# Transposed maxima in a score bank, second projections among the scores, and another order of weight tiles and FFN rounds

**Trace summary.** One profiled execution on the slowest core, in us unless ns is written; L12 is line 12 of the kernel. 1 busy time (PEld: TensorE's weight loads), 2 busy tenths in 40 slices (PEclk: granted clock), 3 DMA queues, 4 the chain that ended last, 5 costly groups with the idle time before them and its releaser, 6 DMA issues.

```text
span 230.2 us, 3351 instructions; the slowest of 8 cores (222.7 to 230.2 us)
## 1 busy us (share of the span) xinstructions
PE 203.8 (89%) x1364; PEld 103.3 (45%) x1364; DVE 112.1 (49%) x194; ACT 88.0 (38%) x128; POOL 92.3 (40%) x72
## 2 busy tenths in 40 slices
PE   8869998668599999999999979879898968999994
PEld 3458755546353344643333323232224254565772
DVE  2999153360564548685988835842113014222332
ACT  2870502202141143353466543455454563222420
POOL 0690193977999089997500014032026200000000
PEclk9999999997999999976999977975589999999999
DMA  4999999898181800000000000000000000000002
GB/s 84 295 301 333 330 263 264 219 293 283 79 238 41 271 1 0 0 1 1 0 4 1 1 0 4 1 0 3 0 0 3 0 3 0 3 0 0 1 3 91
DMA packets 8016, 19.66 MB, mean 85 GB/s; under 512 B 1856, under 2 KB 3392, under 8 KB 7360
## 3 DMA queue, kind: packets, MB, share of 16 engines
q1 hardware_dynamic: 4160, 10.81, 14.8%
q0 software_dynamic: 1872, 7.34, 10.8%
q10 hardware_dynamic: 1968, 1.29, 2.7%
HBM read 18.85 MB, written 0.52 MB: 84 GB/s over the span
## 4 chain that ended last, share of the span: by engine, by line
PE 73%; DVE 15%; ACT 7%; issue 3%; DMA 1%; ACTq 0%
PE psum L1042 8%; PE psum L895 8%; PE psum L788 5%; PE psum L1030 4%; PE psum L1108 4%; PE psum L1012 4%; DVE h L619 4%; DVE max L723 4%; PE psum L1074 3%; PE psum L1095 3%; PE psum L1109 3%; PE psum L1110 3%; PE psum L798 3%; PE psum L830 3%; PE psum L951 3%
## 5 line engine op out<-in xcount | busy, mean ns | idle before, releaser
L723 DVE TENSOR_REDUCE max<-psum 128x1 f32<-128x512 f32 x64 | 40.3, 680 | 7.1 <-PE psum L1012 6.6
L1012 PE MATMUL psum<-k,q 52*128 52x512 f32 x64 | 23.5, 566 | 3.7 <-DVE max L723 2.8
L450 POOL CAST wd_late<-full_late 128x1024 fp32r<-128x1024 f32 x4 | 4.1, 1037 | 52.4 <-DVE full_late L644 52.4
L561 ACT ACTIVATE probs<-psum 128x1024 f32<-128x1024 f32 x16 | 16.4, 1024 | 18.3 <-PE psum L1030 18.3
L1042 PE MATMUL psum<-probs,v 128*32 128x512 f32 x64 | 21.4, 755 | 1.2 <-ACT probs_odd L561 1.1
L895 PE MATMUL psum<-wd_basis,powers 64*128 64x512 f32 x64 | 21.0, 752 | 1.5 <-ACT probs L561 0.9
L420 POOL TENSOR_TENSOR chunk<-chunk 128x2048 f32<-128x2048 f32 x4 | 18.2, 4555 | 8.9 <-DVE o L700 6.2
L561 ACT ACTIVATE probs_odd<-psum 128x1024 f32<-128x1024 f32 x16 | 16.3, 1025 | 14.0 <-PE psum L1030 14.0
L1042 PE MATMUL psum<-probs_odd,v 128*32 128x512 f32 x64 | 21.5, 756 | 0.0
L1030 PE MATMUL psum<-q,k 54*128 54x512 f32 x64 | 17.9, 551 | 0.8 <-ACT probs_odd L561 0.4
L644 DVE COPY_PREDICATED full_late<-seg_words,psum 128x512 f32<-128x512 uint8 x8 | 5.9, 734 | 22.9 <-ACT full_late L507 22.9
(11 more groups left out here) (135 smaller groups left out, 364.0 us busy)
## 6 DMA issues: line engine op xcount, KB each, us to landing
chunk<-in_gu_points POOLq DMA_DIRECT2D x8, 512.0 KB, 7.3
qkv_w<-in_qkv_wT SPq DMA_DIRECT2D x4, 512.0 KB, 9.8
chunk<-in_gu_basis POOLq DMA_DIRECT2D x4, 512.0 KB, 5.7
qkv_w<-in_qkv_wT SPq DMA_DIRECT2D x1, 1024.0 KB, 17.0
v<-in_wd_points SPq DMA_DIRECT2D x1, 1024.0 KB, 18.8
z_table<-in_wd_coefs SPq DMA_DIRECT2D x1, 1024.0 KB, 21.7
powers<-in_wd_powers SPq DMA_DIRECT2D x1, 1024.0 KB, 23.7
out_w<-in_out_wT SPq DMA_DIRECT2D x1, 1024.0 KB, 31.9
```

The lines of the kernel that those rows point to most:

```text
L561: nc.scalar.activation(odd_probs(kt) if m % 2 else even_probs(kt), psum[:, bank:bank + 2, :], ACT.Exp)\
L723: nc.vector.reduce_max(max2[:, m, e, t:t + 1], psum[:, bank, :], AX_X).then_inc(S["ring_read"], 1)
L1012: nc.tensor.matmul(psum[:, ring_bank(("score", s)), :], r(q2[rows, m, t * P:(t + 1) * P]), r(k2[rows, m, :]), start=True, stop=True).then_ ...
```

**Starting point.**

| | before |
| --- | --- |
| time, median of 3 runs | 230.36 us (230.13 to 230.73) |
| profiled execution: its time | 232.05 us |
| profiled execution: span of the slowest core, and of all | 230.2 us, 222.7 to 230.2 us |
| its mean granted TensorE clock, and that of all cores | 0.926, 0.926 to 0.970 |
| busy: TensorE, VectorE, ScalarE, GpSimd | 89%, 49%, 38%, 40% |

**Task.**

```python
# x: (8, 256, 512); cond_2048: (8, 512); everything in float32
x = x + attn(conv(x, cond))          # causal depthwise conv of 8 taps; 16 heads of 32, ALiBi, causal, output projection
x = x + ffn(attn2(x, mask=cond))     # attention over 512 positions, 16 heads of 16, multiplicative key mask

def ffn(y):                          # the weights are splines through few control points
    gate_w, up_w = spline(gate_cp), spline(up_cp)      # 2048 x 512
    down_w = spline(down_cp)                           # 512 x 2048
    return (silu(y @ gate_w.T) * (y @ up_w.T)) @ down_w.T
```

**Change tried.**

- The transposed maxima of the first attention go to the unused columns of the bank of their `t1` tile; `values1` takes over the wait for the output two groups before. The orders of `ORDER1` change. The last of the six weight tiles goes to bank 0, and VectorE overlays it after the masked residual.
- Before the first scores only one tile of the queries and keys of the first projections is spread (`spread_first`); the second query and key projections and the second tile follow steps 0, 1 and 2.
- Shifted scores come three steps behind the transposes of their maxima, and values follow them; the ten weight tiles all lie within steps 5 to 26, and VectorE overlays each of them after the next score's maximum. There are 10 idle matmuls among the scores, 17 before, and three new ones before them.
- In the FFN the activation gate has two buffers, ScalarE takes the next tile's work ahead, and moments 4 and 5 stand where four of five idle matmuls stood.
- GpSimd's wait for the masked residual comes one chunk earlier.

```diff
-ORDER1 = [("s1", 0), ("v1", 0), ("s1", 1), ("turn1", 0), ("v1", 1), ("t1", 0), ("turn1", 1), ("s1", 2), ("t1", 1),
-          ("s1", 3), ("values1", 0), ("turn1", 2), ("t1", 2), ("values1", 1), ("turn1", 3), ("gen", 0), ("t1", 3),
-          ("values1", 2), ("gen", 1), ("gen", 2), ("values1", 3), ("gen", 3), ("proj", 0), ("proj", 1), ("gen", 4),
-          ("proj", 2), ("gen", 5), ("proj", 3)]
+ORDER1 = [("s1", 0), ("v1", 0), ("s1", 1), ("turn1", 0), ("v1", 1), ("t1", 0), ("s1", 2), ("turn1", 1),
+          ("values1", 0), ("t1", 1), ("s1", 3), ("turn1", 2), ("gen", 0), ("values1", 1), ("t1", 2), ("turn1", 3),
+          ("gen", 1), ("values1", 2), ("t1", 3), ("gen", 2), ("proj", 0), ("proj", 1), ("values1", 3), ("gen", 3),
+          ("proj", 2), ("gen", 4), ("proj", 3), ("gen", 5)]
 GEN1 = sum(kind == "gen" for kind, _ in ORDER1)
 
 
-PAIRS1 = [(kind, arg, half) for kind, arg in ORDER1 if kind in ("s1", "t1", "gen") or (kind, arg) == ("proj", 0)
-          for half in range(2 if kind in ("s1", "t1") else 1)]
+PAIRS1 = [("t1" if kind == "turn1" else kind, arg, half) for kind, arg in ORDER1
+          if kind in ("s1", "turn1", "gen") and (kind, arg) != ("gen", GEN1 - 1) or (kind, arg) == ("proj", 0)
+          for half in range(2 if kind in ("s1", "turn1") else 1)]
...
-def shifted_step(m, kt):
-
-    return 8 * (m // 2) + ((14, 16, 17, 20) if m % 2 else (10, 11, 13, 15))[kt]
-
-
-GENS = {9: (6, 7), 20: (8,), 23: (9,), 26: (10,), 29: (11,)}
-IDLES = {0: 3, 1: 1, 5: 1, 7: 1, 9: 1, 10: 2, 11: 2, 12: 2, 13: 2, 14: 2}
+SHIFTED = {0: (7, 9, 10, 12), 1: (11, 13, 14, 16)}
+VALUES = (13, 15, 17, 19)
+GENS = {5: (6,), 8: (7,), 12: (8,), 14: (9,), 16: (10,), 18: (11,), 20: (12,), 22: (13,), 24: (14,), 26: (15,)}
+IDLES = {2: 2, 3: 1, 4: 1, 6: 1, 9: 2, 10: 2, 11: 1}
 
 
 def tensor_order():
 
-    after = {i: [] for i in range(STEPS + 8)}
-    spreads = [("spread", (1, 0)), ("spread", (1, 1)), ("v2", 0), ("v2", 2)] + \
-        [("spread", (g, side)) for g in (2, 3) for side in range(2)]
-    for i, step in enumerate(spreads):
-        after[1 + i].append(step)
+    after = {i: [] for i in range(STEPS + 16)}
+    for i, step in ((0, ("query", 1)), (1, ("key", 1)), (2, ("first", 0)), (3, ("spread", (1, 0))),
+                    (4, ("spread", (1, 1))), (5, ("v2", 0)), (6, ("v2", 2)), (7, ("spread", (2, 0))),
+                    (8, ("spread", (2, 1))), (11, ("spread", (3, 0))), (15, ("spread", (3, 1)))):
+        after[i].append(step)
     for m in range(NM - 1):
         after[CT * (m + 1)].append(("turn", m))
-    for g in range(NG - 1):
+    for g in range(NG):
         for kt in range(CT):
-            for m in (2 * g, 2 * g + 1):
-                i = shifted_step(m, kt)
-                after[i if i != STEPS else STEPS - 1].append(("shifted", (m, kt)))
-            after[8 * g + 15 + 2 * kt].append(("values", (g, kt)))
+            for e in range(2):
+                after[8 * g + SHIFTED[e][kt]].append(("shifted", (2 * g + e, kt)))
         if g < NG - 2:
-            after[8 * g + 23].append(("out", g))
+            after[8 * g + 21].append(("out", g))
+    for g in range(NG):
+        for kt in range(CT):
+            after[8 * g + VALUES[kt]].append(("values", (g, kt)))
     order = []
     for i in range(STEPS):
         order += [("score", 2 * i), ("score", 2 * i + 1)] + after[i]
         order += [("idle", PV2_BANK)] * IDLES.get(i, 0)
         order += [("gen", tile) for tile in GENS.get(i, ())]
-    order += [("turn", NM - 1), ("shifted", (5, 2)), ("values", (2, 1)), ("shifted", (6, 0)), ("shifted", (5, 3)),
-              ("gen", 12), ("values", (2, 2)), ("shifted", (6, 1)), ("gen", 13), ("values", (2, 3)), ("shifted", (6, 2)),
-              ("gen", 14), ("out", NG - 2), ("shifted", (6, 3)), ("gen", 15)]
-    order += [("moments", (n, 0, NG - 1)) for n in range(3)]
-    for kt in range(CT):
-        order.append(("shifted", (NM - 1, kt)))
-        if kt:
-            order.append(("values", (NG - 1, kt - 1)))
-    order += [("moments", (3, 0, NG - 1)), ("values", (NG - 1, CT - 1)), ("out", NG - 1)]
+    order += [("turn", NM - 1), ("shifted", (5, 3)), ("shifted", (6, 1)), ("values", (2, 2)), ("shifted", (6, 2)),
+              ("values", (2, 3)), ("shifted", (6, 3)), ("shifted", (7, 0)), ("shifted", (7, 1)), ("values", (3, 0)),
+              ("shifted", (7, 2)), ("values", (3, 1)), ("shifted", (7, 3)), ("out", NG - 2),
+              ("moments", (0, 0, NG - 1)), ("values", (3, 2)), ("moments", (1, 0, NG - 1)), ("values", (3, 3)),
+              ("moments", (2, 0, NG - 1)), ("out", NG - 1), ("moments", (3, 0, NG - 1))]
     return order + [("moments", (n, NG - 1, NG)) for n in range(EARLY_Z)]
...
-PAIRS = [step for step in ORDER if step[0] in ("spread", "v2", "shifted", "gen")]
+PAIRS = [step for step in ORDER if step[0] in ("first", "spread", "v2", "shifted", "gen")]
 PAIR_BANKS = (2, 4)
+
+
+def vector_order():
+
+    order, late = [], []
+    for step in ORDER:
+        if step[0] == "gen":
+            late.append([step, 1])
+        elif step in RING:
+            order.append(step)
+            if step[0] == "score":
+                for tile in late:
+                    tile[1] -= 1
+                order += [tile for tile, left in late if left == 0]
+                late = [tile for tile in late if tile[1]]
+    return order
+
+
+VECTOR_ORDER = vector_order()
...
+            if slot == ("gen", GEN1 - 1, 0):
+                return 0
...
-                if c == 2:
+                if c == 1:
...
             query_high(0)
             key_high(0)
-            query_high(1)
             act.wait_ge(S["picks_made"], 2)
             act.wait_ge(S["spread"], 1)
-            nc.scalar.activation(r(q2[:, 0:2, :]), psum[:, 0:2, :], ACT.Identity, bias=pick[:, PICKS * P:])\
+            nc.scalar.activation(r(q2[:, 0, :]), psum[:, 0, :], ACT.Identity, bias=pick[:, PICKS * P:])\
                 .then_inc(S["spread_act"], 1)
+            query_high(1)
             key_high(1)
+
+            def first_out(arg, bank):
+                nc.scalar.activation(r(q2[:, 1, :]), psum[:, bank, :], ACT.Identity, bias=pick[:, PICKS * P:])
+                nc.scalar.activation(r(k2[:, 1, :]), psum[:, bank + 1, :], ACT.Copy).then_inc(S["pair_out"], 1)
...
+            nc.scalar.activation(warm[:], ones[:, 0:1], ACT.Silu)
             heads_out(NG - 1)
...
+            def silu(n):
+                act.wait_ge(S["gu_ready"], n + 1)
+                if n >= 2:
+
+                    act.wait_ge(S["inter_out"], n - 1)
+                bank = GU_BANKS[n % 2]
+                nc.scalar.activation(gates[:, n % 2], psum[:, bank:bank + 2, 0:L], ACT.Silu).then_inc(S["silu_out"], 1)
+
             z_copy(0)
             z_copy(1)
-            for n in range(NT):
-                act.wait_ge(S["gu_ready"], n + 1)
-                if n:
-
-                    act.wait_ge(S["inter_out"], n)
-                bank = GU_BANKS[n % 2]
-                nc.scalar.activation(gate[:], psum[:, bank:bank + 2, 0:L], ACT.Silu).then_inc(S["silu_out"], 1)
-                if n + 2 < NT:
-                    z_copy(n + 2)
+            silu(0)
+            z_copy(2)
+            silu(1)
+            z_copy(3)
+
+            def inter_high(n):
                 act.wait_ge(S["inter_out"], n + 1)
                 if n >= 2:
                     act.wait_ge(S["down_step"], n - 1)
                 nc.scalar.activation(r(inter_part(n, 0)), inter_psum(n), ACT.Copy).then_inc(S["inter_high"], 1)
+
+            inter_high(0)
+            for n in range(NT):
+                if n + 1 < NT:
+                    inter_high(n + 1)
+                if n + 2 < NT:
+                    silu(n + 2)
+                if n + 4 < NT:
+                    z_copy(n + 4)
...
-                nc.vector.tensor_scalar(query_max[:, g, :], psum[:, g % 2, 0:P], -1.0, None, ALU.mult)\
+                turned = psum[:, pair1_bank(("t1", g, 0)), L + P:]
+                nc.vector.tensor_scalar(query_max[:, g, :], turned, -1.0, None, ALU.mult)\
                     .then_inc(S["max1_taken"], 1)
...
+            weights_second(GEN1 - 1, pair1_bank(("gen", GEN1 - 1, 0)))
...
-            query_low(1)
             dve.wait_ge(S["spread"], 2)
-            nc.vector.tensor_copy(r(k2[:, 0:2, :]), psum[:, 6:8, :]).then_inc(S["spread_dve"], 1)
+            nc.vector.tensor_copy(r(k2[:, 0, :]), psum[:, 1, :]).then_inc(S["spread_dve"], 1)
...
-            for kind, arg in ORDER:
+            for kind, arg in VECTOR_ORDER:
                 if kind == "gen":
                     weights_second(arg, PAIR_BANKS[PAIRS.index((kind, arg)) % 2])
-                elif (kind, arg) in RING:
+                else:
                     dve.wait_ge(S["ring_filled"], RING.index((kind, arg)) + 1)
                     {"score": maximum, "turn": max_parts, "out": outputs}[kind](arg, ring_bank((kind, arg)))
-                    if (kind, arg) == ("score", 0):
+                    if (kind, arg) == ("score", 1):
```

(71 more changed lines are left out.)

**After the run.** Faster: a run takes 7.1% less time than it did.

The changed kernel takes 214.45 us (median of 4 runs), the kernel before 230.55 us (median of 4 runs beside them). The ratio is 0.929, with a 95% interval of 0.923 to 0.935: faster by 7%. This ratio leaves out one run of each kernel in which cores were granted less clock (251.84 and 218.16 us). The forecast was 218.5 us in a range of 211 to 227.

The account below looks back on a forecast made before the run. TensorE was taken to set the pace, busy for 89% of the span, with 73% of the chain of waits through it. Sum: 230.4 - 5 - 5.5 - 1.5 = 218.4 us; predicted 218.5 us, range 211 to 227.

Parts of the forecast that it names:

- First attention: Transposes of groups 2 and 3 lose 5.0 us of waits, clock gives 1.7, new waits take about 1.7; net 5 us.
- Transition: First query projection to first scores: 6.5 us instead of 8.6, but second projections, 1.9 us each, follow among scores; net nothing.
- Second attention: From 131 to 186 us, 18 us are waits and low clock; a third expected back, 5.5 us.
- FFN: Wait for first gated tile: two moment rounds, 1.0 us each, replace idle matmuls; extra copy costs half a microsecond; net 1.5.
- The way to slower: Among second attention's scores, 110 to 131 us: transfer waits, clock 1.00 to 0.77, 6.3 us more, again in tail; 231 us; slower 0.09.

**Why the forecast held, and where it missed.**

The time, 214.45 us, lies in the range, and the 12 us forecast were 16. The main cause of the gain is that TensorE has useful work where it waited or ran idle matmuls (dummies that nothing reads): from the first scores of the first attention to the end a core waits 15.9 us for 23.1 and runs idle matmuls for 5.3 us for 7.2 (medians of eight cores), 9 of the 16 us. The rest is time in which its other matmuls ran shorter, in the first attention by a higher clock; it was not taken apart further. By stages, from the first query projection of the second attention to the first gate tile a core takes 94.2 us for 101.1, the first attention 49.2 for 54.4, the FFN 40.0 for 42.2. No single part of the change carries it.

- **First attention: 5 us forecast, 4.2 to 5.2 measured.** The transposes of the maxima no longer wait for the outputs whose banks they shared, two waits of 5.0 us together. With only this part undone a core at the full clock took 52.0 us for 49.2, so new waits behind exponentials and maxima took back 2.2 us, where 1.7 were forecast. The rest of the gain is mostly clock, for which 1.7 us were forecast: in the kernel before the fastest core took 53.4 us, others up to 58.5; in the profile after the change every core has the full clock there and takes 49.2 to 49.5 us. In other executions with the same first attention cores took up to 53.0 us at a lower clock, so that the change brings the clock is not shown.
- **Transition: "net nothing" held at the same clock; the steps behind it missed, and so did the clock.** The forecast had the first scores 6.5 us after the first query projection, because only one tile of queries and keys is spread before them, and the second projections, moved among the scores, giving this back. The scores came after 7.0 us, for 8.6 before: 1.6 us earlier, not 2.1. The single tile does not do it: with it, but the second projections ahead of the scores, the scores came 8.6 us after the first query projection again. With the projections there and idle matmuls in their old places, the stretch to the first gate tile took 93.5 us on a core granted about 0.95 of the clock and 97.6 to 97.7 at 0.90; the changed kernel took 93.1 to 93.8 and 97.7, so the gain was given back as forecast. The medians, 96.4 us for 94.2, differ by the clock, which the forecast left out of this step: 0.91 for 0.93 over that stretch, and 0.74 to 0.83 for 0.84 to 1.00 in the first 20 us of scores, where TensorE was without work for 1.1 us for 0.6 (core 3 of each). With the old order of the later steps the changed transition did not pay: on cores granted about 0.95 the stretch took 104.6 us then, 101.0 in the kernel before (one core on another chip, and five cores).
- **Second attention: 5.5 us forecast, 5.3 measured from the first scores to the first gate tile (62.7 + 29.7 for 66.4 + 20.7, medians), and 9.2 on the slowest cores.** The two reasons given were the right ones: four weight tiles leave the tail, and VectorE overlays each tile one score later instead of stopping for ScalarE's copy. Among cores at the same granted clock, 0.96 or 0.97, the stretch from the first query projection to the first gate tile takes 92.1 us in the changed order (two cores of the run with only the first attention undone); with the overlays back in place 94.4 to 95.8, with the four tiles back in the tail 95.6 to 96.3, with shifted scores six steps behind again 92.5, and with all three undone 99.3 and 99.5, so these parts are worth some 3, 4 and 0.5 us and 7.3 together. At about 0.95 the kernel before took 100.9 to 101.2 us there and the changed kernel 93.1 to 93.8, some 7.6 us less. That the size came out at the medians is luck. It was a guess, a third of 18 us of waits and low clock (which would be 6), and the 18 us were counted on the slowest core, granted 0.86 of the clock from the first query projection to the first gate tile where the others had 0.92 to 0.95. The waits went, and the low clock did not: at the median core the granted clock of the stretch fell from 0.95 to 0.93, which gave part of the gain back. By medians alone the overlay's place is worth 2.6 us and the tiles' 1.0, as the tail with the tiles in it had the full clock on all cores, and 0.78 to 1.00 without them; whether their place brings that clock is not shown. Most of the 9 us by which the tail got shorter is work that moved into the score stage: with shifted scores six steps behind again the tail took 25.3 us, but the score stage 61.9 instead of 66.4. The whole old order from the sixth step on cost 9.0 us; what the places of the other six tiles and the seven further idle matmuls share of the remainder stays open.
- **FFN: 1.5 us forecast, 2.2 measured.** Two rounds of moments (matmuls that the gate and up tiles need) take the place of idle matmuls in a wait and leave the later rounds; two sizes were off. A round with moments took 5.25 us and one without them 4.06, so the two that left are worth 1.2 us each and not 1.0; and the first output matmul comes 4.3 us after the first gate tile for 4.0, a delay of 0.3 us and not the half microsecond forecast for an extra copy. That makes 2.1 us. No run undid this part alone.
- **The way to slower came in small part.** The fear was that fewer idle matmuls and shifted scores close behind their maxima would bring waits and a clock of 0.77 to the middle of the second attention. With ten idle matmuls for 17 among the scores the slowest core had 0.96 and 0.92 in the two stretches from 105 to 149 us, and the median core 0.93 over the score stage for 0.95 before; TensorE's waits in that stage fell from 5.9 to 3.3 us. In the tail the slowest core had 0.78, as low as the slowest core before (0.79 from 157 to 186 us), but the tail is 23.4 us long and not 33.4.

Not tried by itself: the wait on GpSimd that moved by one chunk.

**What to carry to other kernels.**

Look first at how much of a fixed piece of work lies in waits: an engine that is 90% busy can still give back 7% if independent work is placed into its waits instead of ahead of the stage or in its tail. An instruction that one engine runs on another's result (here the overlay) belongs where that result is long there, or it ties two chains together. A stage that gets shorter because its work moved elsewhere has saved nothing yet; judge by the sum over both, core by core, and among cores granted the same clock: here four tiles in the tail cost 1.0 us by the medians and 4 us at the same clock.

**What was unexpected of the hardware.**

Short waits went with a long loss of clock. With the second projections ahead of the scores and no idle matmuls, TensorE waited 0.55 and 0.70 us within the first 3.1 us of scores at the full clock, and then ran for 13.6 us at 0.50, the lower of its two levels, 1.2 of 2.4 GHz, although it was busy for 13.59 of these 13.60 us:

```profile
83.80:86.90 3.10, 1.76 (x6) 0.66 (x5) 2.53 (x5) 0.60 (x1) 2.80 (x4) 1.00 0.04 9
86.90:100.50 13.60, 13.59 (x35) 6.81 (x35) 6.77 (x12) 3.32 (x4) 13.36 (x6) 0.50 0.39 114
100.70:130.00 29.30, 28.01 (x146) 12.22 (x145) 21.94 (x39) 19.96 (x24) 19.69 (x12) 0.94 0.00 1
```

The Trainium skill, page "TensorE: Matmul & The Clock Gate", section "What's actually happening", states that the array's clock passes a gate that goes to half when the engine has been idle and opens again with activity. This case's trace agrees with the two levels (1.00 before 86.9 us, 0.50 from there to 100.5), but the fall came after waits of 1.25 us in all, and at half clock a busy engine ran 13.6 us before it rose. What decided how long it stayed down is not shown.
